# Rebuilt last attention and a new change-over to the feed-forward, with products of the identity in TensorE's waits

### What is the reference?

```python
# block L0: 20 heads of 8
h1 = ln(x);  x = attn(h1, h1, q1, k1, v1, o1) + x            # self attention
h2 = ln(x);  x = attn(h2, context, q2, k2, v2, o2) + x       # cross attention
a, g = split(ln(x) @ ff_w1 + ff_b1)                          # 2 x 640 columns
x = (a * gelu(g)) @ ff_w2 + ff_b2 + x                        # feed-forward
# block L1, "the last attention": 8 heads of 20
enc, ca = context[:116], context[116:]                       # 116 keys, 4 tokens
hs = mha(x @ Wq, enc @ Wk, enc @ Wv)                         # main: 128 queries, 116 keys
ca_q1 = einsum('btc,th->bch', ca, Wq_ca)[:, indices]         # 96 different queries, spread over 128
ca_hs1 = mha(ca_q1, x, x)                                    # branch: keys and values are x itself
ca_hs2 = mha(ca_hs1 @ Wq, ca @ Wk_ca, ca @ Wv_ca)            # second branch attention: 4 keys
out = (hs + ca_hs2) @ Wout + b_out + x
```

### What was edited?

The last attention:
- The scores of a sample are computed twice, with the heads on row quarters. The first scores go to `X` (all of `M.S1`), and VectorE takes all eight maxima of a kind (branch or main) in one operation. TensorE turns the negative maxima (`turn_max`), VectorE copies them. The second scores are computed the other way round, keys by queries, into `Y` (all of `M.S2`), and a product of ones by the turned maxima is added. One exponential per kind over 768 or 1024 columns follows, whose result needs no turning. A column of ones in the values gives the sums.
- `turn_p`, the sixteen exponentials with sums per round, `place_blocks` and the turned reciprocals are gone. The weighted result is copied (`copy_u`), turned (`turn_weighted`), divided (`divide`), turned back (`turn_back`) and copied (`copy_back`).
- Values and output projection of the 4 tokens are folded into one matrix `wov` (`tensor_outputs`, four small DMAs on SyncE's queue).
- The context is padded with zero rows to 128, and so is `xT`, so that the projections contract over 128 rows.
- Rounds run from −3 to 9; `scores(i, kind, half)` makes a half of the first scores of sample `i + 1` and of the second scores of sample `i`.

The change-over: `norm.h` has four buffers; GpSimd's normalisations for the feed-forward stand behind steps 33, 35, 36 and 37; the first four samples are turned within the attention's last steps; and the first two tiles stand ahead of the last duo's `turn_back` and output projection.

GpSimd in the attention: the clearing of `caq` (3072 columns at step 3) becomes four smaller ones in the start-up, and the weights' eight parts stand behind steps 10, 11, 15, 16, 20, 21, 25 and 26, where they stood behind every even step from 10 to 24.

Products without use: 12 more zero products at the start-up, and products of the identity, 5 in round −1, 5 in round 0, 3 in each of rounds 5, 6 and 7, and 3 at each of five places in rounds 8 and 9.

```diff
-NORM_STEPS = 4
-LOOKAHEAD = 4
-FOLD_AT, TURN_AT = 3, 4
+NORM_STEPS, NORMS = 4, 4
+OUTPUTS_AT, FOLD_AT, TURN_AT = 2, 3, 4
+SPLIT_AFTER, NORM_AFTER = (10, 11, 15, 16, 20, 21, 25, 26), (33, 35, 36, 37)
...
+        dve.memset(M.ctx_rows[C:128, :, :], 0.0).then_inc(tails_zeroed, 1)
...
-        if k >= 2:
-
-            pool.wait_ge(self.h_used, k - 1)
+        if k >= NORMS:
+
+            pool.wait_ge(self.h_used, k - NORMS + 1)
...
-    TURNED = M.ps[4], M.ps[7]
+    TURNED = M.ps[0:2], M.ps[4:6]
...
+            if bank is A and between is not None:
+                between()
...
+            pool.memset(caq[:, :, :], 0.0).then_inc(zeroed, 1)
+            pool.memset(negmax[:, :, :], 0.0).then_inc(zeroed, 1)
+            pool.memset(a[:, :, D:256], 0.0).then_inc(zeroed, 1)
+            pool.memset(xT[:, N:2 * N], 0.0).then_inc(zeroed, 1)
...
+        def exps(j, kind):
+            rows, cols = members[kind], queries[kind]
+            act.wait_ge(s2_done, 2 * j + kind + 1)
+            if j >= 1:
+                act.wait_ge(pv_done[kind], j)
+            act.activation(p[0:rows, kind, :].rearrange("p (n c) -> p n c", n=HL)[:, :, 0:cols],
+                           Y[0:rows, :].rearrange("p (n c) -> p n c", n=HL)[:, :, 0:cols], ACT.Exp).then_inc(p_ready, 1)
...
+        def reduce_max(j, kind):
+            rows, cols = queries[kind], members[kind]
+            dve.wait_ge(s1_done, 2 * j + kind + 1)
+            if j >= 1:
+                dve.wait_ge(max_turned, 2 * (j - 1) + kind + 1)
+            src = X[0:rows, :].rearrange("p (b k n) -> p b k n", b=2, k=4)[:, :, :, 0:cols]
+            to = negmax[0:rows, kind, :].rearrange("p (k b e) -> p b k e", k=4, b=2)[:, :, :, 0:1]
+            dve.tensor_reduce(to, src, AX.X, ALU.max, negate=True).then_inc(max_ready, 1)
...
+            firsts = (2 * half, 2 * half + 1)
+            seconds = (2 - 2 * half, 3 - 2 * half)
+
+            def sides(j, r, s):
+                rows = slice(32 * r, 32 * r + 32)
+                q = qk[rows, j % RING, T2 * s:T2 * s + T2]
+                k = keys[rows, j % RING, NE * s:NE * s + NE] if kind == MAIN else caq[rows, j, :]
+                return (q, k) if kind == MAIN else (k, q)
+
+            for s in range(S2):
+                for b in range(2):
+                    if one:
+                        r = firsts[b]
+                        q, k = sides(i + 1, r, s)
+                        last1 = pe.matmul(X[0:queries[kind], place(s, r):place(s, r) + members[kind]], q, k, start=True,
+                                          stop=True, tile_position=(32 * r, 0))
+                    if two:
+                        r = seconds[b]
+                        q, k = sides(i, r, s)
+                        pe.matmul(Y[0:members[kind], place(s, r):place(s, r) + queries[kind]], k, q, start=True,
+                                  stop=False, tile_position=(32 * r, 0))
+                if two:
+                    for r in seconds:
+                        rows = slice(32 * r, 32 * r + 32)
+                        last2 = pe.matmul(Y[0:members[kind], place(s, r):place(s, r) + queries[kind]],
+                                          ones[rows, 0:members[kind]], maxT[rows, kind, s, 0:queries[kind]], start=False,
+                                          stop=True, tile_position=(32 * r, 0))
+            if half == 1 and one:
+                last1.then_inc(s1_done, 1)
+            elif one and not two:
+                last1.then_inc(half_done, 1)
+            if two:
+                last2.then_inc(s2_done if half == 1 else half_done, 1)
...
+        def keep_busy(n, bank=PV):
+
+            for _ in range(n):
+                pe.matmul(bank[:, 0:128], M.ident[:, :], M.ident[:, :], start=True, stop=True)
+
+        def between_last():
+
+            pe.wait_ge(max_ready, JOBS)
+            keep_busy(3, M.ps[0])
...
+            scores(i, BRANCH, 0)
+            if i >= B:
+                between_last()
+            at(weighted, i - 1, MAIN)
+            at(turn_back, i - 1, BRANCH)
+            at(turn_max, i, MAIN)
+            at(turn, i + 3)
+            scores(i, BRANCH, 1)
+            if i < 0:
+                between(pe)
+            elif i == 0:
+                keep_busy(5)
+            if i == B:
+                between_last()
+            at(turn_weighted, i - 1, MAIN)
+            at(scores2, i - 1)
+            at(project_out, i - 2)
+            scores(i, MAIN, 0)
+            at(turn_max, i + 1, BRANCH)
+            at(project_v, i + 1)
+            at(weighted, i, BRANCH)
+            if i == B:
+                between_last()
+            at(turn_back, i - 1, MAIN)
+            scores(i, MAIN, 1)
+            at(turn_weighted, i, BRANCH)
+            if i == B:
+                between_last()
+            at(turn_p2, i - 1)
+            at(project_qk, i + 3)
+            if B - 3 <= i < B:
+                pe.wait_ge(v_ready, min(i + 2, B))
+                keep_busy(3, PRJ)
             if i == -1:
...
+                pe.wait_ge(ffn.x_ready, B)
+                keep_busy(5)
...
-                if i in (3, 8):
-                    last.zero(pool, (i - 3) // 5)
+                if i == -SLOTS - 1:
+                    last.zero(pool, 0)
                 elif i == 6:
                     fold.repeat_ca(pool)
-                elif 10 <= i < 10 + 2 * ffn.PARTS and i % 2 == 0:
-                    ffn.split_weights(pool, (i - 10) // 2)
-                elif i in (33, 37):
-                    ffn.gpsimd(pool, (i - 33) // 4, (i - 33) // 4 + 1)
+                elif i in SPLIT_AFTER:
+                    ffn.split_weights(pool, SPLIT_AFTER.index(i))
+                elif i in NORM_AFTER:
+                    ffn.gpsimd(pool, NORM_AFTER.index(i), NORM_AFTER.index(i) + 1)
...
-            start.keep_busy(pe, 3, True)
-            attn.tensor(pe, -4, -2)
+            start.keep_busy(pe, 3)
+            attn.tensor(pe, -4, -3)
+            start.keep_busy(pe, 4)
+            attn.tensor(pe, -3, -2)
             start.spread_vectors(pe, 2)
+            start.keep_busy(pe, 4)
             attn.tensor(pe, -2, -1)
+            start.keep_busy(pe, 4, True)
             start.spread_vectors(pe, 3)
-            attn.tensor(pe, -1, PAIRS)
-            ffn.tensor_ahead(pe, 0, 1)
-            attn.tensor(pe, PAIRS, PAIRS + 1)
-            ffn.tensor_ahead(pe, 1, 2)
-            attn.tensor(pe, PAIRS + 1, PAIRS + 3)
-            ffn.tensor_ahead(pe, 2, ffn.Q)
-            attn.tensor(pe, PAIRS + 3, PAIRS + 4)
-            ffn.tensor(pe, 0)
-            fold.tensor_values(pe)
-            fold.tensor_keys(pe)
-            ffn.tensor(pe, 1, 0, FOLD_AT)
+            attn.tensor(pe, -1, PAIRS - 2)
+            ffn.tensor_ahead(pe, 0, 2)
+            attn.tensor(pe, PAIRS - 2, PAIRS - 1)
+            ffn.tensor_ahead(pe, 2, 3)
+            weighted_rest, turn_weighted, turn_back, project_out = attn.tensor(pe, PAIRS - 1, PAIRS)
+            ffn.tensor_ahead(pe, 3, ffn.Q)
+            weighted_rest(DUOS - 1)
+            ffn.tensor(pe, 0, 0, 1, lambda: turn_weighted(DUOS - 1))
+            ffn.tensor(pe, 0, 1, 2, lambda: turn_back(DUOS - 1))
+            project_out(DUOS - 1)
+            ffn.tensor(pe, 0, 2, 3)
+            for t in range(ffn.Q):
+                ffn.turn_h(pe, ffn.Q + t)
+                if t < 2:
+                    ffn.tensor(pe, 0, 3 + t, 4 + t)
+                elif t == 2:
+                    fold.tensor_values(pe)
+                    fold.tensor_keys(pe)
+            ffn.tensor(pe, 1, 0, OUTPUTS_AT)
+            fold.tensor_outputs(pe)
+            ffn.tensor(pe, 1, OUTPUTS_AT, FOLD_AT)
             fold.tensor_fold(pe)
             ffn.tensor(pe, 1, FOLD_AT, TURN_AT)
-            last.tensor(pe, -LOOKAHEAD, -2)
-            ffn.tensor(pe, 1, TURN_AT)
-            last.tensor(pe, -2, -1)
-            ffn.tensor(pe, ffn.G, 0, SCORES_AT)
-            last.tensor(pe, -1, B + 1, lambda pe: ffn.tensor(pe, ffn.G, SCORES_AT))
+            last.tensor(pe, -3, -2, lambda pe: ffn.tensor(pe, 1, TURN_AT))
+            last.tensor(pe, -2, -1, lambda pe: ffn.tensor(pe, ffn.G, 0, SCORES_AT))
+            last.tensor(pe, -1, B + 2, lambda pe: ffn.tensor(pe, ffn.G, SCORES_AT))
```

837 lines of the change are left out of this document (390 added, 447 removed).

### What does the profiler show before the change?

One profiled execution on the slowest core, in us unless ns is written; L12 is line 12 of the kernel. 1 busy time (PEld: TensorE's weight loads), 2 busy tenths in 40 slices (PEclk: granted clock), 3 DMA queues, 4 the chain that ended last, 5 costly groups with the idle time before them and its releaser, 6 DMA issues.

```text
span 305.1 us, 7344 instructions; the slowest of 8 cores (301.8 to 305.1 us)
## 1 busy us (share of the span) xinstructions
PE 284.9 (93%) x2604; PEld 201.7 (66%) x2604; DVE 184.1 (60%) x462; ACT 161.3 (53%) x520; POOL 141.7 (46%) x249
## 2 busy tenths in 40 slices
PE   7999889998999799999976899999999999999994
PEld 6844556574666566565545687887778877777673
DVE  4466756785968758777714441325656566666662
ACT  2223554654556444645444431247878677777761
POOL 4482677768987856657638611032303303203000
PEclk9986999999999979999999999999999999999997
DMA  6178000000000000000000000000000000000000
GB/s 147 50 189 279 0 3 3 9 0 2 2 2 1 2 3 1 2 2 2 1 2 0 0 2 0 1 2 0 2 0 16 11 2 13 1 12 13 0 14 24
DMA packets 3318, 6.23 MB, mean 20 GB/s; under 512 B 561, under 2 KB 2673, under 8 KB 3026
## 3 DMA queue, kind: packets, MB, share of 16 engines
q1 hardware_dynamic: 3282, 5.76, 6.9%
HBM read 5.10 MB, written 0.66 MB: 19 GB/s over the span
## 4 chain that ended last, share of the span: by engine, by line
PE 78%; POOL 10%; ACT 5%; issue 4%; DVE 1%; POOLq 0%; ACTq 0%
PE scores L728 11%; PE bank L766 6%; PE scores L1502 5%; PE scores L1499 5%; PE scores L1515 5%; PE bank L1087 4%; ACT pT_a L497 3%; PE bank L1552 3%; PE bank L215 3%; POOL blocks_a L388 3%; PE scores L741 3%; PE bank L1474 2%; PE bank L751 2%; PE scores L735 2%; PE bank L1585 2%
## 5 line engine op out<-in xcount | busy, mean ns | idle before, releaser
L497 ACT ACTIVATE pT_a<-scores 128x1024 f32<-128x1024 f32 (+1 forms) x40 | 41.0, 1026 | 50.4 <-PE scores L741 50.4
L554 DVE TENSOR_REDUCE negmax_a<-scores 128x8 f32<-128x1024 f32 (+1 forms) x40 | 47.5, 1188 | 26.1 <-PE scores L728 25.9
L1287 ACT ACTIVATE pT_a<-scores,negmax_l 128x116 f32<-128x116 f32 (+1 forms) x128 | 44.9, 356 | 7.6 <-DVE negmax_l L1353 6.4
L388 POOL TENSOR_TENSOR blocks_a<-qk_a,marks_sb 128x512 f32<-128x512 f32 (+1 forms) x32 | 33.0, 1030 | 25.7 <-ACT qk_a L469 22.4
L1353 DVE TENSOR_REDUCE negmax_l<-scores 96x2 f32<-96x256 f32 (+1 forms) x64 | 26.3, 410 | 28.4 <-PE scores L1499 15.4
L728 PE MATMUL scores<-blocks_a,qk_a 32*128 32x512 f32 (+1 forms) x128 | 38.2, 668 | 2.6 <-ACT pT_a L497 2.6
L735 PE MATMUL scores<-blocks_a,qk_a 32*128 32x512 f32 (+1 forms) x128 | 37.1, 653 | 0.2 <-ACT pT_a L497 0.2
L741 PE MATMUL scores<-maxB_a,all_ones_a 32*128 32x512 f32 (+1 forms) x80 | 33.4, 821 | 0.0
L562 DVE TENSOR_TENSOR maxB_a<-bank,marks_sb 64x512 fp32r<-64x512 f32 x40 | 27.4, 686 | 7.5 <-PE bank L751 6.8
L1234 POOL COPY xpad_l<-X 128x160 f32<-128x160 f32 x8 | 2.6, 320 | 53.2 <-PE bank L1552 53.2
L766 PEld LDWEIGHTS bank<-pT_a,vpad_a 128*32 128x32 f32 (+1 forms) x640 | 16.4, 111 | 14.0 <-issue 13.5
(11 more groups left out here) (198 smaller groups left out, 673.6 us busy)
## 6 DMA issues: line engine op xcount, KB each, us to landing
ff_pack_sb<-in_ff_pack SPq DMA_DIRECT2D x1, 1685.0 KB, 10.0
last_pack_sb<-in_last_pack SPq DMA_DIRECT2D x1, 1360.0 KB, 10.7
out<-yt_l SPq DMA_DIRECT2D x8, 80.0 KB, 1.6
X<-in_x SPq DMA_DIRECT2D x1, 480.0 KB, 5.2
self_pack_sb<-in_self_pack SPq DMA_DIRECT2D x1, 400.0 KB, 5.1
cross_pack_sb<-in_cross_pack SPq DMA_DIRECT2D x1, 400.0 KB, 3.6
ctxT<-in_ctxT SPq DMA_DIRECT2D x1, 360.0 KB, 3.1
X<-in_x SPq DMA_DIRECT2D x1, 160.0 KB, 2.4
```

Source lines behind the costliest of these rows:

```text
L388: pool.tensor_tensor(to[:, :, 0:nk], source.unsqueeze(1).broadcast_to(shape), mask.unsqueeze(2).broadcast_to(shape), ALU.mult).then_inc(re ...
L497: act.activation(pT[0:nk, n % AHEAD, :], S2[0:nk, :], ACT.Exp, scale=scale).then_inc(p_ready, 1)
L554: dve.tensor_reduce(to, src, AX.X, ALU.max, negate=True).then_inc(max_ready, 1)
L1287: last = act.activation(p[0:rows, u, c, at:at + cols], S[c % 2][0:rows, at:at + cols], ACT.Exp, bias=negmax[0:rows, m:m + 1], accum_out=su ...
```

### What were the times without the change?

| | us |
|---|---|
| median of 3 runs | 307.83 (307.4 to 308.22) |
| the profiled execution | 306.83 |
| its span, core 7, the slowest | 305.1 (cores: 301.8 to 305.1) |
| TensorE busy | 284.9, 93% |
| VectorE, ScalarE, GpSimd busy | 184.1, 161.3, 141.7 |
| mean granted TensorE clock, core 7 | 0.977 |

### What was predicted before the run?

The prediction took TensorE's own work to bound the kernel (78% of the chain). Rounds −14.6, front +1.4, change-over −4.7, attention −2.5 and start-up −1.0 sum to −21.4, from 307.83 to 286.4 us, range 278 to 299.

### Did it help?

Faster: a run takes 5.6% less time than it did.

The changed kernel takes 290.30 us (median of 4 runs, 289.89 to 290.41) against 307.62 of the kernel before on the same chip: a ratio of 0.944, with a 95% interval from 0.941 to 0.946. The forecast was 286.4, with a range of 278 to 299. The sign and the size of the gain are right, and the forecast is 3.9 us too low.

A forecast was written before the change was run, and what follows sets the result against it.

The forecast's parts named there:

- Rounds and drain: Last attention's rounds and last sample's chain: 80.65 us instead of 95.3, rounds at 9.8 instead of 12.16; −14.6 us.
- The half of 0.80: Half of the scores in a round: 0.80 us, scaled from 512-column records on four row quarters; bounds 0.54 and 2.27.
- The sum of small products: TensorE's own work in a round of the last attention, added up from its products: 9.03 us, with 0.75 of waits besides.
- The drain: Last sample's chain after the last scores, which nothing covers: 9.8 us, against 11.2 before.
- Front: From the second group's start to the first round: new products outweigh cheaper projections and fewer score chunks; +1.4 us, from 0 to +3.
- Change-over: Attention to feed-forward: GpSimd no longer held for a buffer, first tile begins behind the last weighting; −4.7 us, at worst −1.5.
- Attention: Attention: clearing at step 3 removed, −1.2 us, and weights' split moved, −1.3; together −2.5, bounds −4 and 0.
- Start-up: Start of the kernel: twelve zero products in TensorE's waits keep the clock up; −1.0 us, between 2.2 gained and 1 lost.
- Issue as the bound: Rival for the score halves: quarters start one by one at 0.06, a half takes 1.2 us; +11.8, 298 us; chance 0.18.
- quarters without overlap: Rival for the score halves: row quarters don't overlap, a half takes 2.27 us; +43.5, 330 us; chance 0.04.
- The cost of changes onto the quarters: Rival in the rounds: eight changes onto and off the quarters at 0.19 each, 1.5 instead of 0.64; +6.5, 293 us; chance 0.07.
- the gains outside the rounds stay away: Rival: GpSimd late at the change-over, nothing gained from attention and start-up; +6, 292 us; chance 0.12.

The follow-up runs named there:

- the experiment with two quarters: Against the changed kernel, a half's second scores run on the same two row quarters as its first scores, same 20 records: 356.83 us.
- the first one, on the order: Against the changed kernel, each half issues its four first scores and then its four second scores with their ones, instead of alternating: 290.30 us.

### Why was the prediction right, and where it failed?

- **Rounds and drain, −14.6 forecast, −14.0 measured: right.** The half of 0.80 from records four times as long held (0.81), and the experiment with two quarters shows that it is overlap that makes it; the first one, on the order, left the overlap as it was and shows nothing of it. The sum of small products was 0.6 too low and the waits 0.75 too high, so the rounds fit in part by luck. Up to the last scores they take 70.5, where 70.85 was forecast. The drain was 1.0 too low: the prediction put the identity products in waits, and there they delay the work behind them.
- **Front, +1.4 forecast, +1.9 measured: right**, within its range.
- **Change-over, −4.7 forecast, −4.2 measured: right, in both of its parts.** The first up-tile begins 2.34 us behind the start of the last exponential (155.87 to 158.21), where 2.42 was forecast (156.03 to 158.45) and 9.12 measured before. From it to the second group's first tile it is 15.32 (158.21 to 173.53), where 14.8 was forecast; the wait of 1.06 ahead of that tile wasn't in the sum. What the prediction didn't separate is what brings the gain. The undone order costs 5.0: the turns and the output projection of the last duo are a chain with waits of 0.49, 1.27 and 0.69 that the tiles now cover, and the clock falls when they stand bare.
- **Attention, −2.5 forecast, −2.8 measured: right.** The clearing's part can be read behind step 3, where the distance of two exponentials falls from 4.17 to 3.01, by 1.16 (1.2 forecast). The other 1.6 (1.3 forecast) are the places of the weights' parts; the experiment on them shows that they are worth this by the clock more than by the waits, which the prediction counted first. Before, and after:

```profile
39.41 1.03 ACT L497 ACTIVATE pT_a<-scores 128x1024 f32<-128x1024 f32 x1 [0.92 <-PE scores L741]
43.58 1.02 ACT L497 ACTIVATE pT_a<-scores 128x1024 f32<-128x1024 f32 x1 [0.92 <-PE scores L741]
```

```profile
42.12 1.02 ACT L498 ACTIVATE pT_a<-scores 128x1024 f32<-128x1024 f32 x1 [0.92 <-PE scores L743]
45.13 1.02 ACT L498 ACTIVATE pT_a<-scores 128x1024 f32<-128x1024 f32 x1 [0.78 <-PE scores L743]
```

- **Start-up, −1.0 forecast, +2.64 measured: wrong, and it is 3.6 of the 4.9 us by which the span misses.** Three steps failed, and the first exponentials of the late cores tell them apart. First, the sum had nothing for VectorE's clearing of the context's rows, though the first zero products are queued behind it, and through them the vectors and GpSimd: without that wait they are at 29.0 to 29.2 instead of 30.2 to 30.5, 1.3 less. Second, the prediction put the twelve zero products in TensorE's waits, but four of them lie right ahead of the first scores, where no wait is long enough: without these four they are at 27.7 to 27.8, another 1.4 less. The two make up the +2.64: the kernel before had 27.9. Third, it counted on 1.0 from the clock. The clock was kept at 1.00, but that brings the first exponential no earlier: with the other eight products and the clock at 1.00 it is at 27.7 to 27.8, and with none of them and the clock at 0.50 at 27.6 to 28.1. What the clock gives back there, the products that keep it up use again.
- **The rivals.** The clock was 0.993 or more on every core in every run of the changed kernel, and the identity products are what keeps it there (3.4 us). Issue as the bound (a half of 1.2) and quarters without overlap (2.27) are both refuted by a half of 0.81. The cost of changes onto the quarters is within the 0.81. Of "the gains outside the rounds stay away" the start-up's part came true, and more.

### What carries over to other kernels?

A product without use costs nothing only where a row shows a wait at least as long at that very place; ask for each one what is queued behind it, and for each clearing which engine's first instruction waits for it. A wait of 1 to 1.5 us on TensorE may cost twice itself by the clock that falls behind it (here the same wait was seen with such a fall and without one), so filling it can be worth more than the row says. A duration for a product of one width can be scaled from one of another width if the trace shows the same overlap of row quarters; here that gave 0.80 against 0.81. And before a stage is compared between two traces, look whether its cores start alike: here 3 us lay between cores of one execution.
